# Six-row sums of a decoder kernel's closing stage: other blocks per engine, and VectorE's sum ahead of the preceding block's statistics

## The diff under test

Block 15 goes from VectorE to TensorE, block 14 from TensorE to VectorE, and block 6 from TensorE to GpSimd. TensorE then has nine blocks (0, 1, 4, 5, 8, 10, 12, 13, 15), VectorE four (3, 7, 11, 14) and GpSimd three (2, 6, 9). VectorE's sum leaves `statistics` and becomes a function of its own, `rows_summed`, called one step earlier: in step b VectorE sums block b + 1, if that is one of its own, before it takes the statistics of block b. `y_landed(b)` is the count at which block b's load has landed, and `block_sum(v, b)` the place of the sum; both are unchanged, and so are the loads, the stores and ScalarE's part.

```diff
-DVE_SUMS = (3, 7, 11, 15)
-POOL_SUMS = (2, 9)
+DVE_SUMS = (3, 7, 11, 14)
+POOL_SUMS = (2, 6, 9)
 PE_SUMS = tuple(b for b in range(NBLK) if b not in DVE_SUMS + POOL_SUMS)
...
+    def rows_summed(b):
+        e.wait_ge(s[f"load{b}"], y_landed(b))
+        n = 2 * DVE_SUMS.index(b)
+        e.tensor_reduce(block_sum(v, b), v.yin[b].rearrange("p (k d) -> p d k", k=TOPK), AX.X, ALU.add).then_inc(s["sum_dve"], 1)
+        e.wait_ge(s["sum_dve"], n + 1)
+        e.wait_ge(s["u_in"], 16)
+        e.tensor_tensor(block_sum(v, b), block_sum(v, b), v.yu[:, b, :], ALU.add).then_inc(s["sum_dve"], 1)
+
     def statistics(b):
         if b in DVE_SUMS:
-            e.wait_ge(s[f"load{b}"], y_landed(b))
-            n = 2 * DVE_SUMS.index(b)
-            e.tensor_reduce(block_sum(v, b), v.yin[b].rearrange("p (k d) -> p d k", k=TOPK), AX.X, ALU.add).then_inc(s["sum_dve"], 1)
-            e.wait_ge(s["sum_dve"], n + 1)
-            e.wait_ge(s["u_in"], 16)
-            e.tensor_tensor(block_sum(v, b), block_sum(v, b), v.yu[:, b, :], ALU.add).then_inc(s["sum_dve"], 1)
-            e.wait_ge(s["sum_dve"], n + 2)
+            e.wait_ge(s["sum_dve"], 2 * DVE_SUMS.index(b) + 2)
         elif b in POOL_SUMS:
...
     for b in range(NBLK + 1):
+        if b + 1 in DVE_SUMS:
+            rows_summed(b + 1)
         if b < NBLK:
             statistics(b)
```

## The computation

```python
topk_w, topk_idx = jax.lax.top_k(scores, TOP_K)          # TOP_K = 6 of 64 experts
...
y = jnp.einsum('tkh,tk->th', out_exp.reshape(T, TOP_K, H), topk_w)
gs = jax.nn.silu(hidden_states @ sh_gate.T)
us = hidden_states @ sh_up.T
y = y + gs * us @ sh_down.T
...
x = _layernorm(x + y, axis=-1)                           # 2048 tokens x 256
```

## The kernel as it stood

| | us |
|---|---|
| median of 3 runs | 582.54 (582.5 to 587.96) |
| the profiled execution | 584.68 |
| its span, from the first instruction to the last | 582.9 |
| mean granted clock of TensorE, as a share of full speed | 0.986 |
| TensorE busy | 525.8 (90%) |
| VectorE busy | 389.8 (67%) |
| GpSimd busy | 239.2 (41%) |
| ScalarE busy | 218.4 (37%) |

### Profiler output for the unedited kernel

One profiled execution on the slowest core, in us unless ns is written; L12 is line 12 of the kernel. 1 busy time (PEld: TensorE's weight loads), 2 busy tenths in 40 slices (PEclk: granted clock), 3 DMA queues, 4 the chain that ended last, 5 costly groups with the idle time before them and its releaser, 6 DMA issues.

```text
span 582.9 us, 7010 instructions
## 1 busy us (share of the span) xinstructions
PE 525.8 (90%) x2241; PEld 321.5 (55%) x2241; DVE 389.8 (67%) x952; ACT 218.4 (37%) x441; POOL 239.2 (41%) x277
## 2 busy tenths in 40 slices
PE   7988999998899979999988999977969999997894
PEld 3334477644387744566754558743444555553673
DVE  3563236456958877997985986899875666662375
ACT  5482125721315654125572314510303333331142
POOL 4701002858501967600884901400026677742220
PEclk9999999999989999999999999998998999999998
DMA  7801990101000201010240010999947999996994
GB/s 276 309 1 53 416 401 32 38 0 36 0 2 1 91 1 36 1 37 0 92 148 2 0 36 2 303 272 289 274 151 223 326 332 321 310 297 200 413 414 169
DMA packets 39893, 91.83 MB, mean 158 GB/s; under 512 B 4512, under 2 KB 24384, under 8 KB 39728
## 3 DMA queue, kind: packets, MB, share of 16 engines
q1 hardware_dynamic: 34864, 75.45, 39.7%
q0 software_dynamic: 4992, 15.93, 8.6%
HBM read 67.02 MB, written 24.34 MB: 157 GB/s over the span
## 4 chain that ended last, share of the span: by engine, by line
PE 61%; DVE 20%; ACT 7%; DMA 5%; issue 4%; POOL 2%; SPq 1%; POOLq 0%; DVEq 0%; ACTq 0%
PE mb L745 19%; PE mb L1021 8%; PE kb L934 6%; DMA arena<-y_dram 4%; PE kb L1041 3%; PE kb L893 3%; PE kb L1039 2%; DVE arena L1101 2%; PE kb L773 2%; PE mb L751 2%; DVE cand L1161 2%; DVE arena L1087 2%; PE kb L764 2%; DVE first L1159 2%; DVE arena L1289 1%
## 5 line engine op out<-in xcount | busy, mean ns | idle before, releaser
L745 PE MATMUL mb<-arena 128*128 128x512 f32 x320 | 140.2, 594 | 7.7 <-DVE arena L1142 6.7
L430 POOL TENSOR_TENSOR arena<-arena 128x256 f32<-128x256 f32 (+7 forms) x128 | 76.1, 629 | 125.7 <-PE mb L797 125.7
L745 PEld LDWEIGHTS mb<-arena 128*128 128x128 f32 x320 | 60.1, 190 | 79.7 <-issue 70.1
L934 PE MATMUL kb<-arena 128*128 128x256 f32 x192 | 45.2, 391 | 4.9 <-DVE arena L1329 4.9
L649 ACT ACTIVATE arena<-mb,cols 128x512 f32<-128x512 f32 x24 | 16.5, 687 | 77.8 <-PE mb L745 77.7
L934 PEld LDWEIGHTS kb<-arena 128*128 128x128 f32 x192 | 36.5, 194 | 12.6 <-DVE arena L1329 7.6
L495 POOL DMA_INDIRECT y_dram<-shh,y_all x32 | 32.2, 1008 | 22.0 <-DVE shh L1469 14.2
L1021 PE MATMUL mb<-arena,x3T 128*64 128x352 f32 x224 | 39.3, 472 | 1.9 <-issue 1.9
L1329 DVE SCALAR_TENSOR_TENSOR arena<-mb,cols,arena 128x512 f32<-128x512 f32 x24 | 17.9, 744 | 28.3 <-PE mb L745 28.3
L751 PE MATMUL mb<-zeros,ident 128*128 128x512 f32 x60 | 30.9, 671 | 3.3 <-POOL ident L408 2.2
L1457 DVE TENSOR_TENSOR sgl<-mb,sgl 128x128 f32<-128x128 f32 x32 | 9.3, 292 | 34.9 <-ACT sgl L692 34.9
(11 more groups left out here) (239 smaller groups left out, 1061.2 us busy)
## 6 DMA issues: line engine op xcount, KB each, us to landing
arena<-in_w_experts_dram SPq DMA_DIRECT2D x28, 704.0 KB, 14.0
y_dram<-zeros SPq DMA_DIRECT2D x16, 768.0 KB, 11.1
arena<-y_dram SPq DMA_DIRECT2D x16, 768.0 KB, 13.2
arena<-in_w_experts_down_dram SPq DMA_DIRECT2D x56, 128.0 KB, 13.6
rows_dram<-rows POOLq DMA_DIRECT2D x4, 768.0 KB, 9.1
wextra<-in_w_experts_dram SPq DMA_DIRECT2D x4, 704.0 KB, 7.6
arena<-in_w_experts_down_dram SPq DMA_DIRECT2D x28, 96.0 KB, 14.3
arena<-in_x_dram SPq DMA_DIRECT2D x4, 512.0 KB, 3.5
```

Of the source, the lines that this page charges most:

```text
L430: last = e.tensor_tensor(v.kv[:, hb % 2, :, :, DOFF[d] * NB:DOFF[d] * NB + n], cx[:, :, :, 0:n], cx[:, :, :, d * NB:d * NB + n], ALU.mult)
L745: last = e.matmul(bank, w[:, c, n0:n0 + P], rhs[:, c, :], start=(c == 0), stop=(c == C - 1))
L934: last = e.matmul(kb[k][:, b * D:(b + 1) * D], v.mlp[:, j, t0:t0 + S], v.wdn[:, j, :], start=(j == 0), stop=(j == FJ - 1))
```

## On the chip

Faster: a run takes 0.8% less time than it did.

| | before | after |
|---|---|---|
| median, us (21 runs each) | 585.83 (582.5 to 588.08) | 581.39 (579.15 to 584.41) |
| ratio to before, 95% interval | | 0.992 (0.9905 to 0.9936) |
| the profiled execution, us | 584.68 | 582.91 |
| its span, us | 582.9 | 581.1 |
| closing stage, us | 45.7 | 41.7 |

The changed kernel is faster by 0.8%, 4.4 us between the medians, with 3.7 to 5.6 as the interval; the forecast was 3.83 us. The median of before over 21 runs lies 3.3 us above that of the three runs shown ahead of the prediction, so the absolute 581.39 stands above the forecast of 578.7 though the gain doesn't fall short of it. Single executions scatter over 5 us, more than the change is worth. I therefore also read each kernel by its *closing stage*: from SyncE's issue of the first block load to the end of the span.

What follows compares the result with a forecast made beforehand. The prediction took VectorE's queue behind TensorE's as the bound: 2.35 us from the exchange and 1.5 from the order, 3.83 in all, block 6 nothing, made 582.54 - 3.83 = 578.7 us, range 577.2 to 582.5.

Steps and rivals of the forecast that it cites:

- What bounds the end: Closing stage: VectorE's queue behind TensorE's sets the end, not DMA; block 15 lies ready 4.5 us before VectorE touches it.
- Part 1, the exchange: Blocks 14 and 15 change engines: TensorE's last block ends at 574.9, cost 0; the exchange alone gains 2.35 us.
- Part 2, the order: VectorE's sum in front of the preceding statistics: worth 1.5 us; VectorE then waits 0.9 us for TensorE's block 15.
- Part 3, block 6: Block 6 from TensorE to GpSimd: cost 0, gain 0, GpSimd done 1.7 us before it needs load 9.
- Contention: GpSimd beside VectorE: its sum of block 6 takes 4.4 us, at worst about 5.1, still inside the 1.7 us.
- The clock as a rival: TensorE's 2.0 us idle before block 8 lowers its clock; lasting through the closing three blocks gives 588.0; slower, chance 0.03.
- Sum: Statistics of block 15 start at 574.92 instead of 578.75, 3.83 us less, giving a median of 578.7 us.
- the case without gain: Rival at the kernel's end: the last load or the drain of stores sets the end, 582.5 us, chance 0.04.
- VectorE as the bound: Rival: VectorE's sum of 14 ends over 0.9 us late, 579.8 to 580.8; 580 to 582 shares chance 0.09.
- a short fall of the clock: Rival: TensorE's clock falls for 4 us in the closing three blocks, costing 2 us, 580.7; shares chance 0.09.

Runs made afterwards that it cites:

- e2: Kernel before with the new block lists only, VectorE's sum left inside its own block's statistics: closing stage 43.3 us, ratio 0.9952.
- e4: Changed kernel with block 6 back on TensorE: closing stage 41.6 us, ratio 0.9944.
- e6: Changed kernel with the shift written as a tensor_scalar with one tensor input instead of two: closing stage 41.9 us, ratio 0.9932.
- e1: Changed kernel run again, no edit: closing stage 41.6 us, ratio 0.9932.
- e11: Changed kernel run again on another chip, no edit: closing stage 41.7 us, ratio 0.994.
- e5: Changed kernel with six extra unused statistics of block 14 on VectorE: closing stage 43.0 us.
- e10: Changed kernel with GpSimd's 768-column add split into three adds of 256 columns: closing stage 41.8 us.
- e7: Changed kernel with GpSimd summing 2, 6, 8, 13, one-input shift, block 15 loaded in halves, yu added before the load wait: closing stage 41.8 us, ratio 0.9924.
- e8: Changed kernel with GpSimd summing 2, 6, 8, 13 and the one-input shift, block 15 in one load: closing stage 43.0 us, ratio 0.9957.
- e3: Changed kernel with the old block lists, so only VectorE's sum moved in front: closing stage 43.3 us, ratio 0.9975.
- e9: As e7, with four unused matmuls of zeros on TensorE ahead of block 9: closing stage 40.7 us, ratio 0.9928.

## Review

### Why the prediction was right, point by point

Times in the changed profile are compared after taking 2.16 us off, by which its first load was issued later.

- *What bounds the end.* Right. Loads 14 and 15 took 24.5 and 21.8 us against 24.6 and 21.9 in the earlier trace rows, TensorE's queue kept its times, and the reduction behind it is gone from the chain.
- *Part 1, the exchange.* TensorE's last block was to end at 574.9 and ended at 576.96 - 2.16 = 574.8. e2 has the exchange alone at 2.4 us in the stage, as forecast; the statistics of 15 came 2.5 us earlier than before's.
- *Part 2, the order.* Sum of 14 at 569.5, found 569.39; statistics of 13 and 14 at 572.8 and 573.4, found 572.57 and 573.17, since the step behind a sum was 3.18 and not 3.30; wait for TensorE 0.9, found 0.90. The reordering is worth 43.3 - 41.7 = 1.6 us beside the exchange, 1.5 forecast; 1.4 of it lies ahead of the last statistics (39.0 against 37.6 us into the stage), the rest is how fast the last store lands. The late stores of early blocks cost nothing.
- *Part 3, block 6.* Load 6 at 553.4 by the pitch, found 552.83; load 8 at 557.4, found 557.42; no cost and no gain (e4).
- *Contention: the step that failed.* I had taken it as GpSimd becoming slower, 4.4 us for its sum. The sum took 4.21, as in the earlier trace rows. The one that waited was VectorE, by 1.5 and 1.1 us in a single small operation, and a few more by 0.2. The trace of before had it in small: the shift at 548.47 shown under e6, which the prediction didn't use. It cost nothing: behind both large holds VectorE still waits 0.82 us for block 9, and e6, without them, is no faster. The stretching that I worked out from the Trainium skill ("GPSIMD Engine Reference", section 8) was my reading: the page names the contention with two SBUF inputs, and e6 agrees with that condition, while how it acts, a hold to the end of the instruction, is what the runs showed.
- *The clock as a rival.* It came at the place named, in some executions. Seven profiles have the changed kernel's blocks on TensorE. Behind idle stretches of 2.06, 2.07, 2.17 and 1.99 us (the changed kernel, e1, e11, e2) the clock stayed at 1.00; behind 1.94, 2.09 and 2.11 (e5, e6, e10) it fell to 0.50. Block 8 then took 5.0 us, where I had said 6, and block 12 started 28.1 to 28.4 us into the stage, where it is 28.2 without the fall: 0.2 us at most, since the low clock was over before load 12, as forecast. In e7 and e8, with 3.8 us, it cost more.
- *Sum.* 3.83 us forecast; 4.0 in the closing stage and 4.4 between the medians. The time itself, 581.39, owes its place in the range of 577.2 to 582.5 to the upper end, which I had drawn to the case without gain. It falls between 580 and 582, to which I had given 0.09 for other reasons (VectorE as the bound, a short fall of the clock), and neither is what made it so: the three runs of before that I started from have a median 3.3 us below that of 21. From 585.83 the same gain makes 582.0.

### What to carry to other kernels

Where an engine works through items in order, look at what it does at the moment the last transfer lands: the last item should be with the engine that is free first, and work whose data is at hand belongs in front of a wait for another engine. Price such a move with start-to-start times of the queue and walk them to the end; that gave the closing stages of e2, e3, e4, e6, e9 and e10 to 0.2 us, where the scatter of whole runs was 5, and missed e7 and e8 by 1.1 and 1.8, where I hadn't walked the clock and the hold along with it. Before relieving TensorE of work, look at how long it will then have nothing to do, since the clock that it loses can take more than the work did.

### What the runs showed that I had not expected

- A VectorE instruction with two tensor inputs in SBUF waits for the GpSimd tensor_tensor that is running, however small it is itself: 1.62 us instead of 0.13 for one element per partition beside a 768-column add, at most 0.60 beside adds of 256 columns (e10), 0.18 to 0.21 if its second input is a scalar operand (e6). VectorE's reduction with one input took 2.73 to 2.84 us, with no hold beside GpSimd's adds. GpSimd is held in turn by VectorE's two-input add that started first, and by less than the two overlap: 0.87 instead of 0.72 in the earlier trace rows with 0.27 us of overlap, 0.79 to 0.80 in e7, e8 and e9 with 0.20. That fits a wait better than a slowing in proportion.
- Identical code ahead of the closing stage took 534.8 to 540.4 us over all thirteen profiles, with the clock falling in some executions and not in others. What decides it, and how much of the scatter it makes, was not tested.
- How long TensorE is without work doesn't by itself decide whether its clock falls. After 2.65 us near 160 us it fell in before; after 2.63 at the same place it stayed at 1.00 in e1 (timeline, then the stretch) and e10. After about 2.0 in front of block 8 it fell in three profiles of seven, and after 3.75 and 3.81 (e8, e7) in both. Four unused matmuls in the gap kept it in e9, which took 40.7 us where e7 took 41.8.

```profile
159.41 2.86 PE L934 MATMUL kb<-arena 128*128 128x256 f32 x12 [2.63 <-DVE arena L1329]
```

```profile
160.00:162.00 2.00, 2.00 (x11) 1.77 (x10) 0.61 (x3) 0.00 (x0) 0.00 (x0) 1.00 0.03 8
```
